# A macaron block with routed experts: GpSimd's gathers and scatters written out, with their indices in place

**Trace summary.** The page is one execution under the profiler, slowest core; times in us unless marked ns, Lnnn a source line. Parts: engine busy times, 40 slices in busy tenths (PEclk is TensorE's granted clock), DMA queues, the critical chain, the costliest instruction groups (busy, mean ns, idle before and its releaser), DMA issues. The chain is left out here.

```text
span 937.3 us, 22207 instructions
## 1 busy us (share of the span) xinstructions
PE 628.3 (67%) x6653; PEld 421.7 (45%) x6654; DVE 618.2 (66%) x1428; ACT 363.4 (39%) x768; POOL 534.8 (57%) x968
## 2 busy tenths in 40 slices
PE   1302688898726999999999999622766676656530
PEld 0301566676513455454455544411655465535430
DVE  7988466666637879989998986388444343434336
ACT  2420333444312566666666666420322222222204
POOL 6544777777344455545545333305777777777764
PEclk9999999999966899999999999755788777899865
DMA  7140222222210000001001000000111111111229
GB/s 215 45 135 1 49 59 68 67 67 64 48 45 17 13 19 19 14 19 38 11 11 39 7 2 24 2 22 3 41 40 41 39 39 42 37 41 37 45 62 242
DMA packets 48912, 42.87 MB, mean 46 GB/s; under 512 B 6816, under 2 KB 41920, under 8 KB 48864
## 3 DMA queue, kind: packets, MB, share of 16 engines
q0 software_dynamic: 9536, 19.55, 8.8%
q1 hardware_dynamic: 39328, 22.72, 8.5%
HBM read 25.73 MB, written 16.52 MB: 45 GB/s over the span
## 5 line engine op out<-in xcount | busy, mean ns | idle before, releaser
L951 ACT ACTIVATE hid<-bank,b_c 128x256 f32<-128x256 f32 x312 | 122.5, 475 | 349.6 <-PE bank L805 349.6
L519 POOL DMA_INDIRECT xs<-xn_table,cur x156 | 175.9, 1127 | 90.0 <-POOL cur L512 52.3
L1282 DVE COPY xT<-bank 128x512 f16<-128x512 f16 x78 | 33.1, 425 | 197.2 <-PE bank L792 197.2
L1029 DVE TENSOR_REDUCE q_s<-bank 128x2 f16<-128x512 f32 (+1 forms) x192 | 128.3, 691 | 20.5 <-PE bank L631 9.8
L817 PE MATMUL bank<-w_hl,hid_hl 128*128 x624 | 136.0, 236 | 8.0 <-DVE ys L1298 7.6
L868 ACT ACTIVATE hid<-bank 128x512 f32<-128x512 f32 x192 | 112.6, 594 | 53.4 <-PE bank L619 29.2
L818 PE MATMUL bank<-w_hl,hid_hl 128*128 x624 | 133.3, 235 | 0.0
L819 PE MATMUL bank<-w_hl,hid_hl 128*128 x624 | 132.4, 234 | 0.0
L792 PE MATMUL bank<-ident_h,xs 128*128 128x128 f16 x312 | 33.5, 235 | 107.2 <-DMA xs<-xn_table,cur 106.8
L803 PE MATMUL bank<-xT,w_hl 128*128 128x256 f16 x312 | 92.1, 295 | 13.3 <-issue 5.8
L1291 DVE TENSOR_TENSOR hid_hl<-hid,hid_hl 128x1024 f16<-128x1024 f32 x78 | 95.5, 1225 | 2.7
(11 more groups left out here) (213 smaller groups left out, 1453.8 us busy)
## 6 DMA issues: line engine op xcount, KB each, us to landing
y_table<-ys SPq DMA_DIRECT2D x39, 128.0 KB
xn_table<-xn_hl SPq DMA_DIRECT2D x8, 512.0 KB, 5.5
w_hl<-y_table SPq DMA_DIRECT2D x16, 256.0 KB, 5.2
xs<-xn_table,cur POOLq DMA_INDIRECT x156, 2.7
x<-in_L_attn_x SPq DMA_DIRECT2D x4, 512.0 KB, 5.8
stage<-in_L_ffn_W SPq DMA_DIRECT2D x2, 1024.0 KB, 6.9
out<-x SPq DMA_DIRECT2D x8, 256.0 KB, 3.4
y_table<-ys,cur POOLq DMA_INDIRECT x78
```

Source lines behind the costliest of these rows:

```text
L519: pool.indirect_dma_start(out=xs[:, u, h, :], out_offset=None, in_=xn_table, in_offset=Offset(ap=cur[:, u, 0, h:h + 1], axis=0)).then_inc( ...
L951: ins = act.activation(hid[:, u, ft, :], bank[2 * u + ft // 2][:, (ft % 2) * TILE:(ft % 2 + 1) * TILE], ACT.Gelu_apprx_tanh, bias=b1_c[:, ...
L1029: dve.tensor_reduce(dst, bank[n % 2][:, :].rearrange("p (g k) -> p g k", g=ng), AX.X, ALU.max, negate=True).then_inc(at["max"], 1)
```

**Old kernel.**

| what | value |
|---|---|
| time, median of 3 runs | 915.87 us (914.33 to 921.86) |
| span of the profiled execution | 937.3 us |
| TensorE (PE) busy | 628.3 us, 67% |
| VectorE (DVE) busy | 618.2 us, 66% |
| GpSimd (POOL) busy | 534.8 us, 57% |
| ScalarE (ACT) busy | 363.4 us, 39% |
| first expert stage, first to last gather | 94.5 to 246.4 us of the span |
| second expert stage, first gather to last scatter | 654.2 to 908.8 us of the span |
| GpSimd gathers, all | 156, mean 1127 ns |
| GpSimd scatters, all | 78, mean 1021 ns |

**Computes.**

```python
x = x + 0.5 * ffn(layernorm(x))
x = x + attn(layernorm(x))          # 16 heads of 8, rotary, causal
x = x + 0.5 * ffn(layernorm(x))

def ffn(x):                         # N = 4096 tokens, E = 8 experts, F = 512
    S = sigmoid(xt @ Wg)
    G, I = top_k(S, 2)
    h = gelu(einsum('nd,edf->enf', xt, W1) + b1[:, None, :])
    y = einsum('enf,efd->end', h, W2) + b2[:, None, :]
    combine = zeros((N, E)).at[arange(N)[:, None], I].add(G)
    return einsum('ne,end->nd', combine, y)
```

**Patch.** GpSimd's program of an expert stage is no longer a loop: all 39 tiles (and the six steps in which only scatters are left) are written out, so each index column has a fixed address, and the indirect DMAs name it in `idx` directly. The copies to `cur`, the buffer and its semaphore are gone. The six empty tiles of padding in `idx` and its clearing to zero are gone too. Gathers and scatters keep their order, their waits on TensorE's and VectorE's progress, and the distance of six tiles.

```diff
-        idx = sb("idx", [P, NJ + 6, 2, SUB], U32)
-        cur = sb("cur", [P, 3, 2, SUB], U32)
+        idx = sb("idx", [P, NJ, 2, SUB], U32)
...
-                def pick(j, u):
-                    pool.tensor_copy(cur[:, u, :, :].rearrange("p a b -> p (a b)"),
-                                     idx[:, bass.ds(j, 1), :, :].rearrange("p j a b -> p (j a b)")).then_inc(f["cur"], 1)
-
-                def gather(j, u):
-                    pool.wait_ge(f["tab"], 16 * NC)
-                    settle(j)
+                def gather(j):
+                    if later(j, 3):
+                        pool.wait_ge(f["got"][j % 3], 32 * (j // 3))
+                        pool.wait_ge(f["rows_in"], j - 2)
                     for h in range(SUB):
-                        pool.indirect_dma_start(out=xs[:, u, h, :], out_offset=None, in_=xn_table,
-                                                in_offset=Offset(ap=cur[:, u, 0, h:h + 1], axis=0)).then_inc(f["got"][u], 16)
-
-                def scatter(j, u):
-                    pool.wait_ge(f["y"], j - 5)
-                    settle(j)
+                        pool.indirect_dma_start(out=xs[:, j % 3, h, :], out_offset=None, in_=xn_table,
+                                                in_offset=Offset(ap=idx[:, j, 0, h:h + 1], axis=0)).then_inc(f["got"][j % 3], 16)
+
+                def scatter(j):
+                    pool.wait_ge(f["y"], j + 1)
+                    if later(j, 3):
+                        pool.wait_ge(f["put"][j % 3], 32 * (j // 3))
                     for h in range(SUB):
-                        pool.indirect_dma_start(out=y_table, out_offset=Offset(ap=cur[:, u, 1, h:h + 1], axis=0),
-                                                in_=ys[:, u, h, :], in_offset=None).then_inc(f["put"][u], 16)
-
-                pick(0, 0)
-                for j in range(3):
-                    if j < 2:
-                        pick(j + 1, j + 1)
-                    pool.wait_ge(f["cur"], j + 1)
-                    gather(j, j)
-                
-                def step(i, u):
-                    j = 3 * i + u
-
-                    pool.wait_ge(f["got"][u], 32 * i)
-                    if k > 0 and later(i, 3):
-                        pool.wait_ge(f["put"][u], 32 * (i - 2))
-                    pick(j, u)
-                    pool.wait_ge(f["rows_in"], j - 2)
-                    pool.wait_ge(f["cur"], j + 1)
-                    gather(j, u)
-                    if k > 0 and later(i, 2):
-                        scatter(j, u)
-
-                for j in range(3, 9):
-                    step(j // 3, j % 3)
-                with pool.Fori(3, NR) as i:
-                    for u in range(3):
-                        step(i, u)
-                for j in range(NJ, NJ + 6 if k > 0 else NJ):
-                    i, u = divmod(j, 3)
-                    pool.wait_ge(f["got"][u], 32 * NR)
-                    pool.wait_ge(f["put"][u], 32 * (i - 2))
-                    pick(j, u)
-                    pool.wait_ge(f["cur"], j + 1)
-                    scatter(j, u)
+                        pool.indirect_dma_start(out=y_table, out_offset=Offset(ap=idx[:, j, 1, h:h + 1], axis=0),
+                                                in_=ys[:, j % 3, h, :], in_offset=None).then_inc(f["put"][j % 3], 16)
+
+                for j in range(NJ + LAG if k > 0 else NJ):
+                    if j < NJ:
+                        gather(j)
+                    if k > 0 and later(j, LAG):
+                        scatter(j - LAG)
...
-            dve.memset(idx[:, :, :, :], 0)
```

More of the change, by code:

```diff
@@ L81, in macaron @@
     NS = NJ * SUB
+    LAG = 6
     H, DK = 16, D // 16
@@ L235, in ffn_sems @@
             one = ("first", "second", "norm", "high", "split", "tab", "tr", "trc", "lgt", "member", "count", "top", "gate", "slots", "lo",
-                   "hi", "inv", "idx", "rows_in", "xT", "hmm", "gelu", "hs", "ymm", "y", "comb", "cur")
+                   "hi", "inv", "idx", "rows_in", "xT", "hmm", "gelu", "hs", "ymm", "y", "comb")
             f = {name: sem(f"f{k}_{name}") for name in one}
@@ L1271, in ffn @@
                 st.wait()
-                st.did(dve.tensor_tensor(idx[:, 6:NJ + 6, 1, :], used[:, :].rearrange("p (j s) -> p j s", s=SUB),
+                st.did(dve.tensor_tensor(idx[:, :, 1, :], used[:, :].rearrange("p (j s) -> p j s", s=SUB),
                                          rows_i[:, :].rearrange("p (j s) -> p j s", s=SUB), ALU.add))
-                dve.tensor_scalar(idx[:, 0:NJ, 0, :], rows_i[:, :].rearrange("p (j s) -> p j s", s=SUB), N - 1, None,
+                dve.tensor_scalar(idx[:, :, 0, :], rows_i[:, :].rearrange("p (j s) -> p j s", s=SUB), N - 1, None,
                                   ALU.bitwise_and).then_inc(f["idx"], 1)
```

**Effect.** New time over old: 0.9512, so faster.

The changed kernel takes 874.23 us (median of 4 executions, 869.01 to 876.03) against 915.99 us before (median of 4). The ratio is 0.9512, interval 0.9466 to 0.9558: it is faster by 4.9%. The two medians alone give 0.954, inside that interval.

A forecast was written before the change was run, and what follows sets the result against it. The prediction took GpSimd's back-to-back copies and indirect DMAs to pace the second expert stage, and TensorE to be the next limit in the first. 916 - 52 (second stage) - 19 (first stage) = 845 us, range 826 to 872.

The forecast's parts named there:

- The second stage, forecast 52 us: Second expert stage, paced by GpSimd: dropping the copy and the 0.88 us behind it saves 52 us, all on the path.
- 9 us for head and tail: Second expert stage: about 9 us more saved in the six head tiles and the six scatters at the end.
- The forecast tile of 5.2 us: Second expert stage, full tile: the four DMAs left take about 4 x 1.29 = 5.2 us, where one tile took 6.49.
- The first stage, forecast 19 us: First expert stage: TensorE's loads wait 23.3 us for gathered rows, roughly all that faster gathers can return; 19 us counted.
- What might eat some of it: Both expert stages: TensorE at the lower clock becomes the limit, or gathers are stretched more often; no separate size or chance.
- TensorE at its lower clock: TensorE could become the limit, with 121.29 us busy in 190 at clock 0.85; no separate chance given.
- Gathers stretched by something: GpSimd's gathers could be stretched more often, 1.21 against 0.98 us, eating some of the saving; no separate chance given.
- The way to the other side: GpSimd's straight-line program can't be fed: 0.4 us more before each of 234 DMAs, about 935 us; slower by over 1% 0.04.

**Why the prediction was half right.**

The direction and the mechanism held: GpSimd sets the pace of the second expert stage, and the copy of each tile's indices was in its way. The forecast was 845 us with a range up to 872; it became 874.2 (871 by the ratio of 0.951), a saving of 42 to 45 us instead of 71.

**The main cause of the gain.** Each full tile of the second stage (two gathers and two scatters) went from 6.63 to 5.42 us, because GpSimd no longer copies four index columns between its DMAs. Writing out the loop alone, with the copies kept, gave a tile of 6.61 us and executions of 915 to 943 us, where the kernel before took 914 to 945: no gain. The changed kernel with the copies put back, each made one tile ahead, took 900.7 us and 6.20 us a tile. The copy's price has two parts. The first is its 0.2 us and the gap of 0.88 us behind it, where 0.30 stands before any other DMA: 0.78 us a tile. A run of the kernel before without VectorE's split (the cast of the hidden activations to f16 and the subtraction that leaves their low half) bears that out with a tile of 5.95 us, 0.81 above the 5.14 of four undisturbed DMAs (0.99 + 0.97 + 1.00 + 0.98, with 0.30 before each). The second is a standstill behind that same split, for which a copy or a DMA of GpSimd has to wait when it starts inside it: it cost 0.60 us a tile before the change (6.63 against 6.03 without the split) and about 0.28 after (5.42 against 5.14; this one is an estimate, since the changed kernel was not run without the split). In means over the stage that is 6.03 - 5.14 = 0.89 and 0.60 - 0.28 = 0.32, together 1.21 us a tile or 39 us over 32 tiles.

**The second stage, forecast 52 us.** The forecast was 1.3 us for each of 33 tiles and 9 us for head and tail. It was 45, between the changed kernel and a second profile of the kernel before: 38.8 us in the full tiles, 4.2 in the six tiles ahead of the first scatter and 2.4 behind. The forecast tile of 5.2 us took nearly every DMA as undisturbed, and the tile came out at 5.42; the nine microseconds counted for head and tail were 6.6.

**The first stage, forecast 19 us. This is the step that failed.** It read 23.3 us in which TensorE's loads waited for gathered rows as time that faster gathers would return. In a second profile of the unchanged kernel, of an execution of 922.6 us, this stage ran at 3.36 us a tile instead of 4.01 with no change at all. There TensorE's loads show no wait for gathered rows, although GpSimd stands 25.0 us behind its copies as before. The changed kernel runs at 3.36 too, TensorE busy 95.28 of 100 us in both: the stage gave nothing. The forecast's own look at TensorE, busy 123.16 of 165 us, covered 115 to 280 us, past the stage's last gather at 246.4, and the slower execution. The waits belonged to an execution that was about 21 us longer than the median; the saving was then taken off the median time, where most of it was already in. The span of 937.3 beside a median of 915.87 had shown that the two were not the same, and the forecast did not ask where the 21 us lay.

**What might eat some of it.** TensorE at its lower clock did not become the limit: in the second stage it was busy 114.45 of 160 us, and the granted clock rose from 0.85 to 0.93 while GpSimd still worked back to back. Gathers stretched by something were named, with 1.21 against 0.98 us, but not traced to their cause, VectorE's cast and subtraction. The copy's 0.52 us was stretched by the same cause: without the split it takes 0.20.

**The way to the other side.** A straight-line program that can't be fed fast enough was to add 0.4 us before each of 234 DMAs (on 845 us that makes 939, where the forecast said about 935). It would have shown gaps of more than 0.30 us before the DMAs; in the full tiles of the changed kernel they are 0.30 to 0.32 us.

**What to carry to other kernels.**

A short instruction between long ones on a busy queue costs more than its own length: here 0.2 us of copying stood for 1.2 us a tile, through the wait behind it and because it moved the next DMA into another engine's way. Before waits are counted as savings, the profiled execution's span should be held against the median time, and where they differ by more than the effect in question, the stage that differs is to be found first. A wait moved ahead of the instruction that another wait depends on can be worth half a microsecond each time, but only if nothing else fills the gap: it brought 0.67 us a tile without VectorE's split (6.03 to 5.36) and 0.23 with it (6.63 to 6.40).

**What the runs showed of the hardware.**

A small copy or an indirect DMA of GpSimd that starts while VectorE casts 128 x 1024 elements from f32 to f16, or subtracts two such arrays in SBUF, is held until that instruction is over. A copy of 0.20 us took 0.57 and ended 0.05 us after the cast; a gather of 0.97 us that began in the subtraction took 1.82 and ended 0.87 us after it. Over the six profiles with the split, all 204 copies that began inside the cast or the subtraction ended 0.02 to 0.06 us after it, and 567 of 576 such gathers and scatters 0.80 to 1.16 us after it; the other nine had begun within 0.04 us of the cast's start. Without the two instructions the mean gather fell from 1067 to 984 ns and the mean copy from 361 to 225 ns. A DMA that is already under way when the cast begins is touched less: in these profiles such gathers and scatters took at most 1.34 us, and the 155 of them that had run for 0.6 us or more by then took at most 1.00.

The Trainium skill, page "SBUF — State Buffer", section "Who interferes with whom", states that VectorE and GpSimd share a pair of SBUF ports as an exclusive lock, held for a whole instruction by casts in VectorE's two-port modes, and that a VectorE instruction with two SBUF inputs contends with GpSimd instructions that read SBUF. The traces agree with both, for the copy behind the cast and for the gather, whose indices lie in SBUF, behind the subtraction. That the lock is these ports, and that this cast runs in such a mode, no run here shows by itself; that the two VectorE instructions are the cause, the runs without them do.

The standstill may also be why the kernel before spread so much. Its executions took 914 to 945 us, and 892.67 to 894.21 without VectorE's split. In the first stage, 27 of GpSimd's 38 copies began inside the split in the profile with 4.01 us a tile, and 3 of 38 in the one with 3.36. But with the other waits moved ahead of the copy 30 of 38 began inside it, and the tile took 3.34: if the split is the reason, it is so only together with the long gap behind the copy. What puts an execution on the one track or the other was not tested.
